# Weights held still in the first products, zero rows in the 64-row products: one kernel for convolution attention, performer attention and a mixture of experts

## The chip, the cores and the metric

The kernel runs on one core of a Trainium2 chip. The metric is the device time of one execution in microseconds (us). Each number given as a time of a kernel is the median of several executions; one further execution was recorded by the hardware profiler, and all rows below come from that one.

## The reference

The input `x` is 8 images of 192 channels on 16 x 16 pixels. Three layers follow each other, everything in float32:

```python
# layer 0: attention along the width, on 24 channels
q, k, v = (einsum('bchw,oc->bohw', x, W) for W in (Wq, Wk, Wv))      # 192 -> 24 channels each
beta = softmax(einsum('bchw,blw->bchl', q, k.reshape(b, 384, 16)))   # l = 24*16 rows
x = gamma * einsum('bchw,oc->bohw', einsum('bchl,blw->bchw', beta, v.reshape(b, 384, 16)), Wc) + x
t = tokens(x)                                                        # 2048 tokens of 192
# layer 1a: performer attention, 12 heads of 16, 16 features a head
k, q, v = layernorm(t) @ kqv_w.T + kqv_b
kp, qp = exp(w k - |k|^2/2), exp(w q - |q|^2/2)
y = (qp @ (kp^T v)) / (qp @ sum(kp));   t = t + y @ proj_w.T + proj_b
# layer 1b: mixture of 8 experts, the best 2 per token
g = top2(softmax(layernorm(t) @ gate_w + gate_b))
t = t + sum_e g_e * (gelu(layernorm(t) @ w1[e] + b1[e]) @ w2[e] + b2[e])
```

## The kernel before, in words

Each of the five engines runs one instruction stream of its own; they meet by semaphores. `schedule()` (L60) writes one list of steps by hand (`qkv`, `vT`, `scores`, ... `gate`, and `cut` and `load` steps for expert weights). TensorE, ScalarE, VectorE and GpSimd each walk through this list and do their own part of each step, so the order on every engine is the order of the list. PSUM banks 0 to 6 form a ring: each product that fills a bank is a job with a number, `claim` takes bank number mod 7 and waits until the job seven before it was read out (`drained`), `filled_bank` waits until a job is filled. Bank 7 collects the attention of layer 0.

The stages are these. First the `qkv` steps, four of them, one for each quarter of the image rows (4 rows x 8 images x 16 columns = 512 pixels): the 192 channels lie on partitions as 128 (`xa`) and 64 (`xb`), and for each image row k the 128 pixels are the stationary operand and the 72 columns of `w0a` and `w0b` move (L1114, L1115), two products into one 72-column slice of a bank. The result stands with pixels on partitions, as the next steps need it: ScalarE copies k and v into `kv0` (L711), VectorE multiplies q by a mask of the image's own rows into `q0` (L838). After the fourth quarter VectorE goes through `prepare_weights` (L818): five small operations that build `feat_a`, `feat_n`, `feat_b` and `wc_g` from loaded tables, after waits for those loads. It stands in VectorE's stream ahead of the maxima of the scores (L848). Then `vT` transposes v, and `scores`, `betaT` and `attn` run the first attention (L1134, L1141, L1158); `attnT`, `t0` bring it to tokens.

The second layer is tiled in 8 token tiles of 256 (and 4 chunks of 512): `stats` (VectorE sums, then GpSimd L662 and L665 for the reciprocal deviation), `z`, `zT`, `kqv`, `feat` (L1225 to L1233: features of k and q; heads 0 to 7 fill 128 rows, heads 8 to 11 the other 64), `kv`, `y` (L1253 with 128 rows, L1254 with 64), `yT`, `proj` (L1272 with 128 rows, L1273 with 64), and again `stats`, `z`, `zT`, `gate`. GpSimd walks the same list; between its parts of `stats` stand the `cut` steps that split the expert weights in two parts each (L632 to L649), six per expert, and SP's loads of the next expert's weights wait for these. Then come the choice of experts on VectorE, and 39 tiles of expert work, which take the second half of the time and which the change does not touch.

SP issues all plain loads in one queue, in the order written (L493 to L526), and then waits for the cuts. GpSimd's first operations are clears (`memset`), then it waits for the weights `kqv_raw` (L582) to split them (L583, L585).

Of the kernel before, what the change touches and what calls it, by code (L numbers as in the profile page):

```python
# [28 lines left out]
HB = H - HA  # L29
AUG = D + 1  # L30
# [29 lines left out]
def schedule():  # L60
# [15 lines left out]
    out = [("qkv", q) for q in range(HH // 4)] + [("vT", 0)] + cuts(0)  # L76
# [80 lines left out]
def fills(step, i):  # L157

    if step in ("scores", "betaT"):
        return [(step, b, i[1]) for b in pair_of(i[0])]  # L160
    if step == "kqv":
        return [(step, i, x) for x in range(3)] + [("v", 2 * i + k, 0) for k in range(2)]
    if step == "feat":
        return [("kf", 2 * i + k, 0) for k in range(2)] + [("qf", i, x) for x in range(2)]
    if step in ("qkv", "vT", "attnT", "t0", "zT", "kv", "y", "yT", "proj", "gate", "warm"):
        return [(step, i, 0)]
    return []


def conv_attn_moe_kernel(nc, x_rows, x_tok, w_qkv0, wc_t, gamma, w_kqv, b_kq, b_v, w_feat, proj_t, proj_b, gate_w,  # L170
# [8 lines left out]
    with ExitStack() as ctx:  # L179
# [83 lines left out]
        kq, at = place(4 * own, "kq", [2, 6, CH])  # L263
        kqv_hi, at = place(at, "kqv_hi", [2, 3 * C], F32R)
# [6 lines left out]
        feat_b, at = place(at, "feat_b", [HB, D])  # L271
# [61 lines left out]
        ld_const = sem("ld_const")  # L333
        ld_wc = sem("ld_wc")
# [25 lines left out]
        feat_w_done = sem("feat_w_done")  # L360
        q0_done = sem("q0_done")
# [60 lines left out]
        def drained(key):  # L422
            step, i, k = key
            if step == "qkv":
                return q0_done, i + 1
# [68 lines left out]
        def _(sp):  # L494
            sp.dma_start(w0a[:], w_qkv0[0:P]).then_inc(ld_w0, 16)
            sp.dma_start(w0b[0:CB], w_qkv0[P:C]).then_inc(ld_w0, 16)
# [21 lines left out]
            sp.dma_start(proj_b_sb[:], proj_b.partition_broadcast(P)).then_inc(ld_bias, 16)  # L518
            sp.dma_start(proj_a[:], proj_t[0:P]).then_inc(ld_proj, 16)
# [184 lines left out]
        def _(act):  # L704
            for step, i in order:
                if step == "qkv":

# [41 lines left out]
                elif step == "feat":  # L749
# [14 lines left out]
                    nc.scalar.activation(qpb[0:CB, i % QQ], ps[0:CB], ACT.Exp).then_inc(qp_done, 1)  # L764
# [49 lines left out]
        def _(dve):  # L814
# [3 lines left out]
            def prepare_weights():  # L818

                dve.wait_ge(ld_feat, 32)  # L820
                dve.wait_ge(ld_const, 48)
# [3 lines left out]
                nc.vector.tensor_tensor(feat_b[0:CB], head_mask[0:CB, 0:HB, 0:D],  # L825
                                        feat_w[0:CB, 1].unsqueeze(1).broadcast_to([CB, HB, D]), ALU.mult).then_inc(feat_w_done, 1)
                nc.vector.tensor_scalar(feat_b[CB:P], head_mask[CB:P, HB:HA, 0:D], -0.5, None, ALU.mult).then_inc(feat_w_done, 1)
# [3 lines left out]
            for step, i in order:  # L831
                if step == "qkv":
# [253 lines left out]
        def _(pe):  # L1086
# [18 lines left out]
            for step, i in order:  # L1105
                if step == "qkv":
# [4 lines left out]
                    ps = claim(pe, (step, i, 0))  # L1111
                    for k in range(4):
                        dst = ps[:, k * 3 * CK:(k + 1) * 3 * CK]
                        mm(dst, xa[:, 4 * i + k], w0a[:], start=True, stop=False)  # L1114
                        ins = mm(dst, xb[0:CB, 4 * i + k], w0b[0:CB], start=False, stop=True)  # L1115
                    ins.then_inc(filled, 1)
                elif step == "vT":
                    pe.wait_ge(ld_const, 48)
# [25 lines left out]
                elif step == "attn":  # L1144
                    p, t = i
                    g = 2 * p // GB
                    if p == 0 and t == 0:
                        pe.wait_ge(v_t_done, 1)
                        pe.wait_ge(pads_done, 2)
# [12 lines left out]
                elif step == "attnT":  # L1162

                    pe.wait_ge(pads_done, 2)
# [48 lines left out]
                elif step == "feat":  # L1213
# [5 lines left out]
                    wb = feat_b[:].rearrange("p h d -> p (h d)")  # L1219
# [13 lines left out]
                    mm(ps[0:CB], wb, x6[:, 5], start=True, stop=True).then_inc(filled, 1)  # L1233
# [239 lines left out]
```

## Time and profile before

| | |
|---|---|
| median of 3 runs | 451.1 us (449.95 to 452.25) |
| the profiled execution | 448.92 us, its span 447.1 us |
| mean granted clock of TensorE | 0.857 of full speed |
| TensorE products | busy 386.5 us, 86% of the span |
| VectorE | 221.1 us, 49% |
| ScalarE | 146.5 us, 33% |
| GpSimd | 183.6 us, 41% |

Busy shares are means over stages with different limits; what bounds a stage is read from the rows of that stage. PE is TensorE's products, PEld its weight loads (which run beside products), DVE is VectorE, ACT ScalarE, POOL GpSimd, SP the queue of loads. A product on float32 operands shows as two records ("x2"). A product's busy time overlaps that of the next one, so what a product costs the stream is read from one row's start to the next row's start. The granted clock is given as a share of 2.4 GHz: 1.00 is 2.4 GHz, 0.50 is 1.2 GHz.

### The profile page before, as it was taken

The page shows a single profiled execution, that of the slowest core. Times are in us where ns is not written, and L with a number is a line of the kernel's source. Part 1 is how long each engine was busy: PE and PEld are TensorE (multiplying, and loading weights), DVE is VectorE, ACT ScalarE, POOL GpSimd, SP SyncE. Part 2 cuts the span into 40 slices and gives each one's busy share as a digit, 9 for nine tenths or more (in the row PEclk, how much of TensorE's full clock was granted, in tenths as well). Part 3 has the DMA queues.
Part 4 walks back from the last instruction along what each step waited for, and adds up shares of the span by engine and source line. Part 5 has one row for each costly group of instructions (what it writes and reads, how often), then busy time and mean ns, then how long its engine had stood idle before and what let it go on. Part 6 is the DMA issues. An engine that isn't in the chain of part 4 may idle for free.

```text
span 447.1 us, 6970 instructions
## 1 busy us (share of the span) xinstructions
PE 386.5 (86%) x2255; PEld 326.2 (73%) x2255; DVE 221.1 (49%) x503; ACT 146.5 (33%) x321; POOL 183.6 (41%) x185
## 2 busy tenths in 40 slices
PE   7989989899999999620549999999999999999625
PEld 4755454687786677520539999999999999999513
DVE  0054466596451387969743344344344344343335
ACT  1135531324422222100024444444434434443113
POOL 1294005159820378889052434434434434412200
PEclk8555988689999999855558999999999999999955
DMA  6934000002410056560020111111111111210076
GB/s 161 246 124 125 1 1 1 0 1 82 125 43 0 8 164 165 152 165 31 0 72 23 52 54 43 51 54 44 51 54 41 51 54 43 51 29 20 28 234 198
DMA packets 26587, 31.79 MB, mean 71 GB/s; under 512 B 6161, under 2 KB 21594, under 8 KB 26554
## 3 DMA queue, kind: packets, MB, share of 16 engines
q1 hardware_dynamic: 22810, 22.39, 17.6%
q0 software_dynamic: 3744, 8.95, 6.7%
q8 instruction: 21, 0.34, 0.3%
q14 instruction: 12, 0.10, 0.1%
HBM read 23.83 MB, written 7.50 MB: 70 GB/s over the span
## 4 chain that ended last, share of the span: by engine, by line
PE 45%; DVE 8%; DMA 3%; issue 1%; POOL 0%; ACT 0%; SPq 0%; ACTq 0%; DVEq 0%; POOLq 0%
PE bank L1367 10%; PE bank L1355 6%; PE bank L1368 5%; PE bank L1339 3%; PE bank L1343 3%; PE bank L1342 3%; PE bank L1344 3%; PE bank L1341 3%; PE bank L1340 3%; PE bank L1320 2%; DVE t_tok L1080 2%; PE bank L1310 2%; DMA y_back<-y_rows 2%; DMA y_rows<-y_sb,to_row 1%; PE bank L1369 1%
## 5 line engine op out<-in xcount | busy, mean ns | idle before, releaser
L688 POOL DMA_INDIRECT y_rows<-y_sb,to_row x39 | 38.5, 986 | 106.1 <-DVE y_sb L1062 102.9
L1054 DVE TENSOR_TENSOR h_lo<-bank,h_hi 128x384 fp32r<-128x384 f32 x78 | 39.9, 553 | 82.3 <-ACT h_hi L795 82.3
L1367 PE MATMUL bank<-w_all,h_hi 128*128 x234 | 71.8, 369 | 0.8 <-DVE y_sb L1062 0.7
L1368 PE MATMUL bank<-w_all,h_lo 128*128 x234 | 58.6, 250 | 0.0
L786 ACT ACTIVATE h_f<-bank 128x384 f32<-128x384 f32 x78 | 38.4, 492 | 50.8 <-PE bank L1344 50.8
L679 POOL DMA_INDIRECT z_in<-z_rows,from_row x39 | 37.9, 973 | 30.9 <-DVE from_row L1022 14.2
L1367 PEld LDWEIGHTS bank<-w_all,h_hi 128*128 128x128 f32 x234 | 44.0, 188 | 1.2 <-issue 1.2
L1368 PEld LDWEIGHTS bank<-w_all,h_lo 128*128 128x128 f32 x234 | 44.7, 191 | 0.0
L778 ACT CAST zs_hi<-bank 128x256 fp32r<-128x256 f32 x39 | 14.6, 375 | 84.9 <-PE bank L1320 84.9
L662 POOL TENSOR_SCALAR var_eps<-mean_var 128x2 f32<-128x2 f32 x16 | 3.9, 246 | 75.8 <-DVE mean_var L880 75.8
L795 ACT CAST h_hi<-bank 128x384 fp32r<-128x384 f32 x78 | 33.4, 486 | 1.5 <-PE bank L1355 1.5
L1062 DVE TENSOR_REDUCE y_sb<-bank 128x192 f32<-128x384 f32 x39 | 21.8, 558 | 23.2 <-PE bank L1369 23.2
L1355 PE MATMUL bank<-ident,h_f 128*128 128x128 f32 x234 | 31.9, 272 | 0.0
L1339 PE MATMUL bank<-w_all,zs_hi 128*128 x78 | 30.2, 388 | 0.5 <-issue 0.5
L1355 PEld LDWEIGHTS bank<-ident,h_f 128*128 128x128 f32 x234 | 27.9, 140 | 1.2
L1344 PE MATMUL bank<-b_hl,expert_row 128*128 128x384 f32 x78 | 26.7, 342 | 0.0
L1340 PE MATMUL bank<-w_all,zs_lo 128*128 x78 | 26.7, 342 | 0.0
L1342 PE MATMUL bank<-w_all,zs_hi 128*128 x78 | 26.6, 341 | 0.0
L1341 PE MATMUL bank<-w_all,zs_hi 128*128 x78 | 26.6, 341 | 0.0
L1343 PE MATMUL bank<-w_all,zs_lo 128*128 x78 | 26.6, 341 | 0.0
L1046 DVE TENSOR_TENSOR zs_lo<-bank,zs_hi 128x256 fp32r<-128x256 f32 x39 | 16.6, 425 | 9.3 <-ACT zs_hi L778 6.9
L649 POOL TENSOR_TENSOR w_all<-w_raw,w_all 128x1152 fp32r<-128x1152 f32 x8 | 21.0, 2620 | 0.4
(201 smaller groups left out, 849.8 us busy)
## 6 DMA issues: line engine op xcount, KB each, us to landing
w_raw<-in_w_dram SPq DMA_DIRECT2D x8, 576.0 KB, 4.2
w_raw<-in_w_dram SPq DMA_DIRECT2D x8, 384.0 KB, 3.5
w_raw<-in_w_dram SPq DMA_DIRECT2D x16, 192.0 KB, 3.9
y_back<-y_rows SPq DMA_DIRECT2D x8, 384.0 KB, 7.7
t_tok<-in_x_tok_dram SPq DMA_DIRECT2D x1, 1536.0 KB, 8.0
z_rows<-z_tok SPq DMA_DIRECT2D x8, 192.0 KB, 2.6
xa<-in_x_rows_dram SPq DMA_DIRECT2D x4, 256.0 KB, 4.3
out_dram<-out_a SPq DMA_DIRECT2D x8, 128.0 KB, 2.0
```

The costliest lines, as they stand in the source:

```text
L688: nc.gpsimd.indirect_dma_start(out=y_rows, out_offset=bass.IndirectOffsetOnAxis(ap=to_row[:, j:j + 1], axis=0), in_=y_sb[:, j % Y_RING], i ...
L786: nc.scalar.activation(h_f[:, j % 2, half * HALF:(half + 1) * HALF], hid_bank(j, half)[:, 0:HALF], ACT.Gelu).then_inc(gelu_done, 1)
L1054: nc.vector.tensor_tensor(h_lo[:, j % 2, three], bank[5 + half][:, 0:HALF].rearrange("p (k t) -> p k t", k=3), h_hi[:, j % 2, three].bitca ...
L1339: mm(dst, hi[:, 0:P], a, start=True, stop=False)
L1340: mm(dst, lo[:, 0:P], a, start=False, stop=False)
L1341: mm(dst, hi[:, 0:P], b, start=False, stop=False)
L1342: mm(dst, hi[:, P:], c, start=False, stop=False)
L1343: mm(dst, lo[:, P:], c, start=False, stop=False)
L1344: mm(dst, expert_row[:, j:j + 1].broadcast_to([P, P]), b12_hl[:, at:at + HALF], start=False, stop=True).then_inc(h_filled, 1)
L1355: ins = nc.tensor.transpose(bank[5 + half][:, k * P:(k + 1) * P], h_f[:, j % 2, f * P:(f + 1) * P], ident[:])
L1367: mm(dst, h_hi[:, j % 2, f], both, start=(f == 0), stop=False)
L1368: mm(dst[:, 0:C], h_lo[:, j % 2, f], both[:, 0:C], start=False, stop=False)
```

## The change

It has two parts.

The first products. The 192 channels are now loaded as 96 and 96. For each quarter the 72 weight columns are the stationary operand and all 512 pixels move: two products (channels 0 to 95 and 96 to 191) into one bank, 72 rows by 512. ScalarE copies this into a new buffer `x3` (three slots), a new step `qkvT` transposes it back in four pieces of 72 x 128, and the old reads by ScalarE and VectorE follow on `qkvT`. The identity and the row masks are loaded between the first and the second quarter of x.

The rows. `proj_bb`, `kv_b` and `feat_b` are cleared at the start on GpSimd and used over all 128 rows (or columns), so that the products of `y`, `proj` and the second q product of `feat` run over 128 instead of 64; ScalarE's exponential of `qpb` covers 128 partitions instead of 64.

```diff
-    out = [("qkv", q) for q in range(HH // 4)] + [("vT", 0)] + cuts(0)
+    out = [("qkv", 0), ("qkv", 1), ("qkvT", 0), ("qkv", 2), ("qkvT", 1), ("qkv", 3), ("qkvT", 2), ("qkvT", 3), ("vT", 0)]
+    out += cuts(0)
...
+        x3, _ = place(at - X3 * CH * 4, "x3", [X3, CH])
-        feat_b, at = place(at, "feat_b", [HB, D])
+        feat_b, at = place(at, "feat_b", [HA, D])
...
-            sp.dma_start(own_rows[:], batches).then_inc(ld_rows, 16)
-                sp.dma_start(xa[:, four].rearrange("c h b -> c (h b)"), x_rows[0:P, cols]).then_inc(ld_x[q], 16)
-                sp.dma_start(xb[0:CB, four].rearrange("c h b -> c (h b)"), x_rows[P:C, cols]).then_inc(ld_x[q], 16)
-            sp.dma_start(ident[:], eye).then_inc(ld_const, 16)
+                sp.dma_start(xa[0:CX, four].rearrange("c h b -> c (h b)"), x_rows[0:CX, cols]).then_inc(ld_x[q], 16)
+                sp.dma_start(xb[0:CX, four].rearrange("c h b -> c (h b)"), x_rows[CX:C, cols]).then_inc(ld_x[q], 16)
+                if q == 0:
+                    sp.dma_start(ident[:], eye).then_inc(ld_eye, 16)
+                    sp.dma_start(own_rows[:], batches).then_inc(ld_rows, 16)
...
+            sp.wait_ge(pads_done, 5)
             sp.dma_start(proj_a[:], proj_t[0:P]).then_inc(ld_proj, 16)
...
+            nc.gpsimd.memset(proj_bb[:], 0.0).then_inc(pads_done, 1)
+            nc.gpsimd.memset(kv_b[:], 0.0).then_inc(pads_done, 1)
+            nc.gpsimd.memset(feat_b[:], 0.0).then_inc(pads_done, 1)
...
+                    ps = filled_bank(act, (step, i, 0))
+                    if i >= X3:
+                        act.wait_ge(filled, JOB["qkvT", i - X3, 0] + 1)
+                    nc.scalar.copy(x3[0:3 * CK, i % X3], ps[0:3 * CK]).then_inc(x3_done, 1)
+                elif step == "qkvT":
...
-                    nc.scalar.activation(qpb[0:CB, i % QQ], ps[0:CB], ACT.Exp).then_inc(qp_done, 1)
+                    nc.scalar.activation(qpb[:, i % QQ], ps[:], ACT.Exp).then_inc(qp_done, 1)
...
+                dve.wait_ge(pads_done, 5)
...
-                        mm(dst, xa[:, 4 * i + k], w0a[:], start=True, stop=False)
-                        ins = mm(dst, xb[0:CB, 4 * i + k], w0b[0:CB], start=False, stop=True)
+                    mm(ps[0:3 * CK], w0a[0:CX], xa[0:CX, four].rearrange("c h b -> c (h b)"), start=True, stop=False)
+                    mm(ps[0:3 * CK], w0b[0:CX], xb[0:CX, four].rearrange("c h b -> c (h b)"), start=False,
+                       stop=True).then_inc(filled, 1)
+                elif step == "qkvT":
+                    pe.wait_ge(x3_done, i + 1)
+                    ps = claim(pe, (step, i, 0))
+                    for k in range(4):
+                        ins = nc.tensor.transpose(ps[:, k * 3 * CK:(k + 1) * 3 * CK], x3[0:3 * CK, i % X3, k * P:(k + 1) * P],
+                                                  ident[0:3 * CK, 0:3 * CK])
...
-                    mm(ps[0:CB], wb, x6[:, 5], start=True, stop=True).then_inc(filled, 1)
+                    mm(ps[:], feat_b[:].rearrange("p h d -> p (h d)"), x6[:, 5], start=True, stop=True).then_inc(filled, 1)
...
-                        ins = mm(ps[:, at + HA * AUG:at + H * AUG], qpb[0:CB, chunk, tok], kv_b[0:CB, i], start=True, stop=True)
+                        ins = mm(ps[:, at + HA * AUG:at + H * AUG], qpb[:, chunk, tok], kv_b[:, i], start=True, stop=True)
...
-                        ins = mm(dst, y_t[CB:P, i % 2, k, P:], proj_bb[CB:P], start=False, stop=True)
+                        ins = mm(dst, y_t[:, i % 2, k, P:], proj_bb[:], start=False, stop=True)
```

On TensorE, at the end of the first products, the stream before reads as follows; `bank3` takes the fourth quarter, `kv0` and `q0` are k, v and q with pixels on partitions, and L1134 are the first scores.

```order
L1114 MATMUL bank3<-w0a,xa 128x72
L1115 MATMUL bank3<-w0b,xb 128x72
L1123 MATMUL bank4<-ident,kv0 128x128 [waits kv0_done,ld_const]
L1123 MATMUL bank4<-ident,kv0 128x128 x2
L1134 MATMUL bank5<-kv0,q0 128x384 [waits q0_done]
L1134 MATMUL bank6<-kv0,q0 128x384
```

In the changed kernel the same place reads as follows; `x3` is the buffer of results with channels on partitions, `ident` the identity.

```order
L1132 MATMUL bank5<-xa,w0a 72x512 [waits ld_x3]
L1133 MATMUL bank5<-xb,w0b 72x512
L1141 MATMUL bank6<-ident,x3 128x72 [waits x3_done]
L1141 MATMUL bank6<-ident,x3 128x72 x3
L1141 MATMUL bank0<-ident,x3 128x72 [waits x3_done]
L1141 MATMUL bank0<-ident,x3 128x72 x3
L1150 MATMUL bank1<-ident,kv0 128x128 [waits x3_done,kv0_done,ld_const]
L1150 MATMUL bank1<-ident,kv0 128x128 x2
L1161 MATMUL bank2<-kv0,q0 128x384 [waits q0_done]
```

Eight products of 72 columns a quarter became two of 512 columns and four transposes, and the transposes of the last two quarters stand behind the last product, the very last one waiting for ScalarE's copy.

On SP, at the head of the queue of loads, before:

```order
L495 DMA w0a<-in_w_qkv_dram 128x72
L496 DMA w0b<-in_w_qkv_dram 64x72
L497 DMA own_rows<-in_batches_dram 128x2
L500 DMA xa<-in_x_rows_dram 128x512
L501 DMA xb<-in_x_rows_dram 64x512
```

And now:

```order
L503 DMA w0a<-in_w_qkv_dram 96x72
L504 DMA w0b<-in_w_qkv_dram 96x72
L507 DMA xa<-in_x_rows_dram 96x512
L508 DMA xb<-in_x_rows_dram 96x512
L510 DMA ident<-in_eye_dram 128x128
L511 DMA own_rows<-in_batches_dram 128x2
```

The first quarter of x moved one place forward; the identity came from behind the last quarter to behind the first, so that the other three quarters stand one place later, and all loads behind x keep their place.

## Rows read from the trace of the kernel before

**Rows 1.** Windows (busy per engine PE, PEld, DVE, ACT, POOL; PE clock; DMA).
```profile
8.00:20.00 12.00, 12.00 (x40) 9.53 (x40) 0.72 (x2) 0.76 (x4) 0.53 (x1) 0.51 0.99 257
35.00:46.00 11.00, 11.00 (x38) 5.38 (x36) 4.08 (x8) 5.62 (x13) 3.24 (x2) 0.51 0.43 127
60.00:80.00 20.00, 16.18 (x73) 8.74 (x72) 13.58 (x41) 2.51 (x5) 5.86 (x11) 0.83 0.00 1
```
**Rows 2.** Timeline of PE, first and last record of first products (start, busy).
```profile
7.31 0.41 PE L1114 MATMUL bank<-w0a,xa 128*128 128x72 f32 x2 [1.45 <-DMA xb<-in_x_rows_dram]
...
26.04 0.70 PE L1115 MATMUL bank<-w0b,xb 64*128 64x72 f32 x2
```
**Rows 3.** Timeline of all engines at the start, SP's issues of loads.
```profile
2.87 0.48 SPq L501 DMA_DIRECT2D xb<-in_x_rows_dram  x1
...
16.39 0.47 SPq L515 DMA_DIRECT2D feat_w<-in_w_feat_dram  x1
```
**Rows 4.** DMA view up to 50 us: KB each, median us from issue to landing.
```profile
xb<-in_x_rows_dram SPq DMA_DIRECT2D x4, 128.0 KB, 4.9
...
feat_w<-in_w_feat_dram SPq DMA_DIRECT2D x1, 4.0 KB, 4.3
```
**Rows 5.** Timelines of POOL, then DVE, around VectorE's preparation of weights.
```profile
20.70 2.61 POOL L585 TENSOR_TENSOR kqv_lo<-kqv_raw,kqv_hi 128x1152 fp32r<-128x1152 f32 x1
...
26.38 2.21 POOL L602 TENSOR_TENSOR b_hl<-b_raw,b_hl 8x960 fp32r<-8x960 f32 x1
...
27.54 1.20 DVE L822 TENSOR_TENSOR feat_a<-head_mask,feat_w 128x128 f32<-128x128 f32 x1
...
29.95 2.15 DVE L848 TENSOR_REDUCE neg_max<-bank 128x1 f32<-128x384 f32 x4
```
**Rows 6.** Waits up to 50 us (total, times, longest): GpSimd ahead of its first cut.
```profile
POOL kqv_hi L583 <- DMA kqv_raw<-in_w_kqv_dram: 16.7, 1, 16.7
```
**Rows 7.** Timeline of ACT, an operation on 512 columns.
```profile
106.72 0.59 ACT L764 ACTIVATE qpb<-bank 64x512 f32<-64x512 f32 x1 [0.41 <-PE bank L1233]
```
**Rows 8.** Timeline of PE, one tile's `y`, `yT` and `proj`.
```profile
161.12 0.40 PE L1253 MATMUL bank<-kv_a,qpa 128*128 128x136 f32 x2
161.44 0.43 PE L1254 MATMUL bank<-kv_b,qpb 64*128 64x68 f32 x2
...
162.60 0.33 PE L1261 MATMUL bank<-ident,y_tok 128*128 128x128 f32 x1
...
163.10 0.49 PE L1272 MATMUL bank<-proj_a,y_t 128*128 128x192 f32 x2
163.52 0.59 PE L1273 MATMUL bank<-proj_bb,y_t 64*128 64x192 f32 x2
...
165.08 0.33 PE L1189 MATMUL bank<-ident,z_tok 128*128 128x128 f32 x1
```
**Rows 9.** Timeline of PE, `feat`: products that all run over 128 rows.
```profile
101.34 0.39 PE L1226 MATMUL bank<-feat_n,kq 128*128 128x128 f32 x2
101.56 0.33 PE L1227 MATMUL bank<-feat_b,kq 128*128 128x64 f32 x2
101.73 0.44 PE L1225 MATMUL bank<-feat_a,kq 128*128 128x128 f32 x2
```
**Rows 10.** Timeline of PE, the q products of `feat` and what follows them.
```profile
118.46 1.08 PE L1230 MATMUL bank<-kq,feat_a 128*128 128x512 f32 x2
...
121.33 0.33 PE L1189 MATMUL bank<-ident,z_tok 128*128 128x128 f32 x1
```
**Rows 11.** Windows over the second layer, columns as in rows 1.
```profile
118.00:150.50 32.50, 32.50 (x184) 22.78 (x183) 9.62 (x25) 10.52 (x18) 6.07 (x5) 1.00 0.14 42
150.50:182.70 32.20, 32.20 (x187) 23.48 (x187) 24.17 (x81) 6.45 (x11) 25.49 (x27) 1.00 0.48 133
152.04:185.87 33.83, 31.87 (x184) 23.08 (x182) 25.79 (x85) 7.17 (x13) 28.45 (x31) 1.00 0.50 139
```
**Rows 12.** Waits from 100 to 190 us: GpSimd for VectorE's sums (total, times, longest).
```profile
POOL var_eps L662 <- DVE mean_var L880: 30.5, 5, 26.6
```

More of the change, by code:

```diff
@@ L29 @@
 HB = H - HA
+CX = C // 2
+X3 = 3
 AUG = D + 1
@@ L164, in fills @@
         return [("kf", 2 * i + k, 0) for k in range(2)] + [("qf", i, x) for x in range(2)]
-    if step in ("qkv", "vT", "attnT", "t0", "zT", "kv", "y", "yT", "proj", "gate", "warm"):
+    if step in ("qkv", "qkvT", "vT", "attnT", "t0", "zT", "kv", "y", "yT", "proj", "gate", "warm"):
         return [(step, i, 0)]
@@ L333, in conv_attn_moe_kernel @@
         ld_const = sem("ld_const")
+        ld_eye = sem("ld_eye")
         ld_wc = sem("ld_wc")
@@ L360, in conv_attn_moe_kernel @@
         feat_w_done = sem("feat_w_done")
+        x3_done = sem("x3_done")
         q0_done = sem("q0_done")
@@ L424, in drained @@
             if step == "qkv":
+                return x3_done, i + 1
+            if step == "qkvT":
                 return q0_done, i + 1
@@ L820, in prepare_weights @@
                 dve.wait_ge(ld_feat, 32)
-                dve.wait_ge(ld_const, 48)
+                dve.wait_ge(ld_const, 32)
+                dve.wait_ge(pads_done, 5)
                 nc.vector.tensor_tensor(feat_a[:], head_mask[:, :, 0:D],
@@ L824, in prepare_weights @@
                 nc.vector.tensor_scalar(feat_n[:], head_mask[:, :, 0:D], -0.5, None, ALU.mult).then_inc(feat_w_done, 1)
[L825 removed]
+                nc.vector.tensor_tensor(feat_b[0:CB, 0:HB], head_mask[0:CB, 0:HB, 0:D],
                                         feat_w[0:CB, 1].unsqueeze(1).broadcast_to([CB, HB, D]), ALU.mult).then_inc(feat_w_done, 1)
[L827 removed]
+                nc.vector.tensor_scalar(feat_b[CB:P, 0:HB], head_mask[CB:P, HB:HA, 0:D], -0.5, None, ALU.mult).then_inc(feat_w_done, 1)
                 dve.wait_ge(ld_wc, 32)
@@ L831, in _ @@
             for step, i in order:
-                if step == "qkv":
+                if step == "qkvT":
                     if i == 0:
@@ L1111, in _ @@
                     ps = claim(pe, (step, i, 0))
+                    four = slice(4 * i, 4 * i + 4)
+                    mm(ps[0:3 * CK], w0a[0:CX], xa[0:CX, four].rearrange("c h b -> c (h b)"), start=True, stop=False)
+                    mm(ps[0:3 * CK], w0b[0:CX], xb[0:CX, four].rearrange("c h b -> c (h b)"), start=False,
+                       stop=True).then_inc(filled, 1)
+                elif step == "qkvT":
+                    if i == 0:
+                        pe.wait_ge(ld_eye, 16)
+                    pe.wait_ge(x3_done, i + 1)
+                    ps = claim(pe, (step, i, 0))
                     for k in range(4):
-                        dst = ps[:, k * 3 * CK:(k + 1) * 3 * CK]
-                        mm(dst, xa[:, 4 * i + k], w0a[:], start=True, stop=False)
-                        ins = mm(dst, xb[0:CB, 4 * i + k], w0b[0:CB], start=False, stop=True)
+                        ins = nc.tensor.transpose(ps[:, k * 3 * CK:(k + 1) * 3 * CK], x3[0:3 * CK, i % X3, k * P:(k + 1) * P],
+                                                  ident[0:3 * CK, 0:3 * CK])
                     ins.then_inc(filled, 1)
                 elif step == "vT":
-                    pe.wait_ge(ld_const, 48)
+                    pe.wait_ge(ld_const, 32)
                     pe.wait_ge(kv0_done, 2 * (HH // 4))
@@ L1148, in _ @@
                         pe.wait_ge(v_t_done, 1)
-                        pe.wait_ge(pads_done, 2)
+                        pe.wait_ge(pads_done, 5)
                     if 2 * p % GB == 0 and t == 0 and g:
@@ L1162, in _ @@
                 elif step == "attnT":
-                    pe.wait_ge(pads_done, 2)
+                    pe.wait_ge(pads_done, 5)
                     pe.wait_ge(attn_done, i + 1)
@@ L1218, in _ @@
                     wa, wn = feat_a[:].rearrange("p h d -> p (h d)"), feat_n[:].rearrange("p h d -> p (h d)")
-                    wb = feat_b[:].rearrange("p h d -> p (h d)")
+                    wb = feat_b[:, 0:HB].rearrange("p h d -> p (h d)")
                     x6 = kq[:, i % 2]
```

4 lines of the change are left out of this document (2 added, 2 removed).

## The prediction

> **What bounds the kernel now.** I read the windows first, then TensorE's timeline stage by stage, then the waits of the other engines. In the first stage the reader is to see TensorE busy without a gap and yet at half clock: 12.00 of 12.00 us at a granted 0.51, the 1.2 GHz level [rows 1]. The first products run from 7.31 to 26.74 us [rows 2]; 32 products of 72 columns take 19.4 us, 0.61 each; the first record, 0.41, is still at the high level, the last, 0.70, at the low. The low level lasts on through the scores up to 46 us [rows 1]. From 118 to 182.7 us TensorE is busy in every microsecond at 1.00 [rows 11], so there the stream of products is the bound. But in the later half of it GpSimd is close behind: 28.45 of 33.83 us busy [rows 11], and it waited for VectorE's sums only 30.5 - 26.6 = 3.9 us in that window (the one wait of 26.6 us is the one that ends at its start) [rows 12]. The experts behind it are not touched.
>
> **Part 1, the first products.** A quarter was 8 products of 72 columns; it is now 2 products of 512 columns and 4 transposes. Three float32 products of 512 columns take 121.33 - 118.46 = 2.87 us at 2.4 GHz, 0.96 each [rows 10]; I take 0.92 for ones that follow each other, 1.84 a quarter, or twice that, 3.7, at 1.2 GHz. The four transposes I take at half a float32 product of 128 columns, 0.22 [rows 9], so 0.45 a quarter at the high level, 0.9 at the low.
>
> Loads: before, x's first quarter was issued up to 2.87 and freed TensorE at 7.31 [rows 2, 3]. It moves one place of about 0.5 us forward, to about 6.8. Four issues later, at 2.4 + 4 x 0.5 = 4.4, stands the second quarter's second half, which with 4.9 us to landing [rows 4] is there at about 9.3; the others come before they are needed. At the high level: first quarter 6.8 to 8.6, second 9.3 to 11.2, and with transposes between, the fourth ends at about 16; ScalarE's copy of 512 columns adds 0.6 [rows 7], the last transposes, two copies and VectorE's mask some 1.5: q and v are done at about 18, against 27.5 before. At the low level all through: 6.8 + 4 x 3.7 + 4 x 0.9 + 0.6 + 1.5, which is 27, a gain of under 1 us.
>
> What is late next is not TensorE. VectorE must go through the preparation of weights ahead of the first maximum, and that waits for `feat_w`: issued at 16.39, 4.3 us to landing, so 20.7 [rows 3, 4]. SP's queue up to there has the same loads and bytes, so I leave it there; any clock that lets TensorE finish by then gives the same time. Before, the preparation began at 27.54 and the first maximum at 29.95, 2.4 us [rows 5]. Of these `feat_a` took 1.20 and ended at 28.74, just behind GpSimd's 2.21 us subtraction that ended at 28.59 [rows 5]: I read it as held up by it. At 20.70 GpSimd starts a like subtraction, of 2.61 us, up to 23.31 [rows 5], and `feat_a` arrives in that very moment. So I let `feat_a` end at 23.4, add the 1.2 us of the other four operations and 0.2 for small casts of GpSimd that now stand beside them: first maximum at 24.8, a gain of 29.95 - 24.8 = **5.1 us**. Ends: with no holding up, 20.7 + 1.5, a gain of 7.7; held until the 2.21 us subtraction is through as before, a gain of 0. I take 5.1, since the two rows are of the same pair of operations.
>
> Here the Trainium skill speaks against the change ("SBUF — State Buffer", section "SBUF: two separate sides"): VectorE and GpSimd share one port pair, whichever starts first has it for its whole instruction and the other is fully blocked. The trace agrees: 28.74 against 28.59. By the rule the sum is the same 5.1 if the subtraction starts first, and about 2 us better if the load lands just ahead of it.
>
> From the first maximum on the order is as before: TensorE will have filled all its banks and stood idle, so I expect the same low level through the scores and no further gain; at the high level that stage would give back up to some 2 us more.
>
> Costs at nothing: three clears on GpSimd, which is idle for 16.7 us there [rows 6]; SP's wait for them (it stands behind `feat_w`, issued at 16.39); four copies on ScalarE, which has 0.76 us of work in 12 [rows 1], only the last one on the path and counted; the exponential on 128 instead of 64 partitions, the columns being the same 512.
>
> **Part 2, the rows.** One tile's `y` takes 162.60 - 161.12 = 1.48 us for two products of 136 and two of 68 columns, its `proj` 165.08 - 163.10 = 1.98 for four of 192 columns [rows 8]. Where all products run over 128 rows, 128 columns take 0.22 and 64 columns 0.17 [rows 9]. By these, 136 columns are 0.23, 68 columns 0.17 to 0.22 (I take 0.22), 192 columns 0.33. So `y` is 0.90 and `proj` 1.32 when no product changes the number of rows: 0.58 and 0.66 a tile less. A zero row costs nothing by this, as columns set the time: 64 rows by 192 columns took 0.5 [rows 8], more than 128 rows should. The three q products of a chunk, 2.87 [rows 10], become 4 x 0.22 = 0.88 each, 2.64: 0.23 a chunk. Ends: 0 if the surplus is not from the change of rows, and the full values.
>
> Where it counts: TensorE is the bound up to tile 0's `proj` at about 150.5. Ahead of that lie `y` of tiles 0 to 2, `proj` of tile 0 and all four chunks: 3 x 0.58 + 0.66 + 4 x 0.23 = **3.3 us**. Behind it lie five `y` and seven `proj`, 5 x 0.58 + 7 x 0.66 = 7.5 us. But GpSimd's cuts stand between its parts of the statistics, in a fixed order, and it has only 3.9 us of waiting to give [rows 12]. I let 0.6 of it stay in the first step, where TensorE also has a `kv` step, so **3.3 us**, and GpSimd is late next: TensorE then idles some 0.6 us a step. The cuts behind that stage and the loads they free move with it.
>
> **Sum.** 5.1 + 3.3 + 3.3 = 11.7 us, against the profiled execution's own 448.92: 437.2. The runs lie 1.0 (the lowest) to 3.3 above that execution, the median 2.2; I add about 1 and forecast **438 us**.
>
> **Rivals.**
> 1. GpSimd does not bind, and the whole 7.5 us counts, 4.2 more: 434; with `feat_a` not held up, 432. For it: a part of GpSimd's busy time may be itself waiting for VectorE. Against: its order is fixed and the waits are only 3.9 us. Chance 0.17.
> 2. The first stage gives nothing: the clock stays at 1.2 GHz, as it did with TensorE fully busy [rows 1], or the preparation is held up to the end. 438 + 5.1 = 443. For it: from 8 us on a busy TensorE kept the low level. Against: any mix of levels that ends by 20.7 is enough, and the warm-up products of 384 columns, ahead of the first ones, had left the high level [rows 2]. Chance 0.12.
> 3. The rows bring nothing, the change doesn't do what it says: 438 + 6.6 = 444.6. For it: I see no 64-row product between two others of its kind, so the surplus could belong to these addresses. Against: the products over 128 rows beside it [rows 9]. Chance 0.07. The Trainium skill ("TensorEngine Tiling (Array Packing)", section "Tiling Modes") counts 64 rows as a mode of two tiles that can work in parallel, which padding would give up; it also says, under "Key Properties" in that section, that changing the mode drains TensorE. No row here shows two 64-row products side by side; the 0.5 us for 192 columns fits the draining.
> 4. Slower: with TensorE no longer full from 118 to 186 us, the granted clock falls there. The work left is 32.50 + 32.20 - 10.8 = 53.9 us at 2.4 GHz [rows 11]; each us of it at the low level costs one more. From 10.8 + 5.1 = 16 us of it at 1.2 GHz on, everything is lost; with half of it, 27 us, the time is 438 + 11.7 + 11 = 461. For it: with 16.18 of 20 us busy the clock was 0.83 [rows 1]. Against: the idle pieces would be 0.6 us each, and a TensorE at half clock is the bound again and full. Chance 0.04.
>
> **How the numbers follow.** The forecast has 0.60 and a range of its own of 434 to 442; the rivals have 0.17, 0.12, 0.07 and 0.04. A range of 431 to 446 holds the forecast, rival 1 and rivals 2 and 3. Within 0.5% (about 2.3 us, what a measurement of this kernel can tell from no change) lies only a sum of rivals 2 and 3, about 0.02; slower is rival 4 and what I have not seen, 0.04; faster 0.94.
>
> **What would show it.** Step 1: the first products' records of 512 columns 0.46 us apart at clock 1.00, `feat_a` starting near 20.7 and ending near 23.4, the first maximum near 24.8, and TensorE idle ahead of the first `betaT`. Step 2: `proj`'s products 0.33 apart, `y` 0.9 a tile. Step 3: tile 0's statistics on GpSimd about 8.4 us earlier than 152.04, those of tile 7 about 11.7 earlier, and no wait of GpSimd for VectorE's sums between. The forecast is wrong if the waits of GpSimd there stay at 3.9 us, if the first maximum comes before 23 or after 27, or if the clock in the padded stage is under 1.00.

## The result, and the profile after

| | before | after |
|---|---|---|
| median of all executions | 451.4 us (449.95 to 452.25) | 436.1 us (434.35 to 438.82) |
| the profiled execution, its span | 448.92, 447.1 us | 438.82, 436.5 us |
| mean granted clock of TensorE | 0.857 | 0.860 |
| TensorE products | 386.5 us, 86% | 369.4 us, 85% |
| VectorE | 221.1 us, 49% | 225.6 us, 52% |
| GpSimd | 183.6 us, 41% | 185.5 us, 42% |

The ratio is 0.967 (0.9611 to 0.9728). A second set of the two kernels gave 436.2 against 449.8 us, ratio 0.9681 (0.9552 to 0.981). The ratios leave out every execution more than 1.5% above the fastest of its kernel in the same set, while the medians hold all, so a ratio can differ from the quotient of two medians. The forecast was 438, the sum of its steps 11.7 us; the two profiled executions are 10.1 us apart and the medians 15.3. One and the same kernel differs by some 10 us from execution to execution here, and its mean granted clock with it (the kernel before beside e1: 442.31 us at 0.871, 453.02 at 0.851); the profiled one was the slowest of the four behind the 436.1. So I compare stretches of the trace below, and totals only by ratios or medians.

The first products, PE (start, busy, line, operation):

```profile
6.46 1.35 PE L1132 MATMUL bank<-xa,w0a 96*72 96x512 f32 x2
7.66 1.02 PE L1133 MATMUL bank<-xb,w0b 96*72 96x512 f32 x2
8.51 1.02 PE L1132 MATMUL bank<-xa,w0a 96*72 96x512 f32 x2
...
15.02 0.47 PE L1141 MATMUL bank<-ident,x 72*128 72x72 f32 x4 [0.42 <-ACT x L723]
16.00 0.52 PE L1150 MATMUL bank<-ident,kv 128*128 128x128 f32 x3 [0.52 <-issue]
16.45 3.36 PE L1161 MATMUL bank<-kv,q 32*128 32x384 f32 x14
26.38 1.64 PE L1161 MATMUL bank<-kv,q 32*128 32x384 f32 x2 [6.57 <-ACT scores_e L741]
```

In the kernel before, the first products ended past 26 us [rows 2]; now q is complete and the scores begin at 16.45. The products follow each other in 0.86 us. Then TensorE has filled its banks and idles for 6.57 us. Who keeps it waiting, from DVE's timeline and then POOL's:

```profile
21.51 0.29 DVE L841 TENSOR_TENSOR feat_a<-head_mask,feat_w 128x128 f32<-128x128 f32 x1 [5.14 <-DMA feat_w<-in_w_feat_dram]
21.72 2.63 DVE L843 TENSOR_SCALAR feat_n<-head_mask 128x128 f32<-128x128 f32 x1
...
25.12 2.39 DVE L867 TENSOR_REDUCE neg_max<-bank 128x1 f32<-128x384 f32 x5
```

```profile
21.53 2.73 POOL L598 TENSOR_TENSOR kqv_lo<-kqv_raw,kqv_hi 128x1152 fp32r<-128x1152 f32 x1
```

VectorE waits 5.14 us for `feat_w`, and then `feat_n` lasts 2.63 us, until GpSimd's subtraction is through; the first maximum comes at 25.12, in [rows 5] it was 29.95.

The windows, columns as in [rows 1]:

```profile
8.00:20.00 12.00, 10.87 (x47) 4.87 (x45) 1.43 (x4) 4.01 (x13) 0.00 (x0) 0.89 0.85 233
60.00:80.00 20.00, 16.75 (x59) 8.10 (x59) 11.83 (x38) 2.24 (x4) 7.00 (x12) 0.67 0.01 1
140.00:160.00 20.00, 19.27 (x136) 17.00 (x135) 14.14 (x46) 5.64 (x10) 12.37 (x14) 1.00 0.34 96
160.00:180.00 20.00, 14.16 (x92) 12.12 (x90) 19.40 (x50) 4.10 (x7) 18.59 (x19) 0.86 0.62 175
```

In the first, the clock is 0.89 instead of 0.51. In the second it is 0.67 instead of 0.83 [rows 1]: the first sign of a loss. In the last, TensorE is idle for 5.84 us, and VectorE and GpSimd are the full ones.

One tile's `y` and `proj` on PE, to be held against [rows 8]:

```profile
141.42 1.02 PE L1260 MATMUL bank<-kq,feat_b 128*128 128x512 f32 x2
142.28 0.40 PE L1280 MATMUL bank<-kv_a,qpa 128*128 128x136 f32 x2
142.51 0.33 PE L1281 MATMUL bank<-kv_b,qpb 128*128 128x68 f32 x2
...
143.14 0.28 PE L1288 MATMUL bank<-ident,y_tok 128*128 128x128 f32 x1
...
143.58 0.49 PE L1299 MATMUL bank<-proj_a,y_t 128*128 128x192 f32 x2
143.91 0.49 PE L1300 MATMUL bank<-proj_bb,y_t 128*128 128x192 f32 x2
...
144.88 1.87 PE L1271 MATMUL bank<-v_aug,kp 128*128 128x136 f32 x13
```

`y` takes 0.86 us (1.48 before), `proj` 1.30 (1.98), the third q product ahead of them 0.86. Last, GpSimd's waits (total, times, longest) from 146 to 178 us:

```profile
POOL var_eps L675 <- DVE mean_var L899: 22.9, 2, 22.5
POOL w_all L645 <- DMA w_raw<-in_w_dram: 0.5, 1, 0.5
```

The 22.5 us end where the stage begins; in it GpSimd waits 0.4 us for VectorE, where it was 3.9 [rows 12].

### The profile page after: what moved, and what is told of

Read it like the earlier page. It is cut to its first block, busy times and chain, and to the rows that moved or that the text cites. A ratio compares the mean times of both kernels' runs of the same rounds, so it can differ in the third digit from the quotient of the medians.

```text
span 436.5 us, 6917 instructions
## 1 busy us (share of the span) xinstructions
PE 369.4 (85%) x2223; PEld 315.9 (72%) x2223; DVE 225.6 (52%) x503; ACT 148.2 (34%) x325; POOL 185.5 (42%) x188
## 4 chain that ended last, share of the span: by engine, by line
PE 46%; DVE 8%; DMA 3%; issue 1%; POOL 0%; ACT 0%; SPq 0%; ACTq 0%; DVEq 0%; POOLq 0%
PE bank L1394 10%; PE bank L1382 6%; PE bank L1395 5%; PE bank L1366 3%; PE bank L1370 3%; PE bank L1369 3%; PE bank L1368 3%; PE bank L1371 3%; PE bank L1367 3%; PE bank L1347 2%; DVE t_tok L1099 2%; PE bank L1337 2%; DMA y_back<-y_rows 1%; DMA y_rows<-y_sb,to_row 1%; PE bank L1396 1%
## 5 line engine op out<-in xcount | busy, mean ns | idle before, releaser
L1065 DVE TENSOR_TENSOR zs_lo<-bank,zs_hi 128x256 fp32r<-128x256 f32 x39 | 16.5, 424 | 9.1 <-ACT zs_hi L796 6.6
```

## The experiments

Starts in each kernel's profiled execution, in us: the first maximum (M), the first `t0` (T), the first `kqv` (K), VectorE's sums for the second statistics of tile 0 and tile 7 (V0, V7: `mean_var`), GpSimd's part of the same two (S0, S7), the first expert product (X), and the span.

| kernel | M | T | K | V0 | V7 | S0 | S7 | X | span |
|---|---|---|---|---|---|---|---|---|---|
| before | 29.95 | 61.92 | 82.05 | 151.65 | 183.27 | 152.04 | 184.85 | 231.91 | 447.1 |
| after | 25.12 | 56.88 | 80.30 | 146.21 | 174.40 | 146.60 | 176.10 | 224.03 | 436.5 |
| after_once_more | 24.82 | 56.56 | 79.98 | 145.89 | 175.64 | 146.28 | 177.63 | 227.09 | 440.6 |
| e1_first_products | 25.32 | 57.27 | 80.73 | 147.55 | 179.16 | 147.94 | 180.75 | 228.34 | 441.7 |
| e2_rows_only | 30.69 | 62.22 | 82.34 | 148.06 | 176.82 | 148.44 | 178.53 | 225.36 | 440.9 |
| e3_weights_later | 17.12 | 49.29 | 69.43 | 135.18 | 164.84 | 135.57 | 166.83 | 213.39 | 426.1 |
| e4_cuts_earlier | 24.20 | 58.14 | 78.27 | 143.72 | 170.23 | 146.50 | 171.33 | 218.05 | 431.4 |
| e5_rows_grouped | 29.87 | 63.91 | 84.04 | 152.28 | 181.11 | 152.66 | 182.82 | 229.51 | 444.0 |
| e6_gap_filled | 23.94 | 56.55 | 73.13 | 135.29 | 163.46 | 135.68 | 165.46 | 213.72 | 427.8 |
| e7_split_later | 21.55 | 55.47 | 75.59 | 141.03 | 170.11 | 141.42 | 171.82 | 219.62 | 432.1 |
| e8_cuts_without_rows | 23.98 | 55.72 | 79.14 | 149.02 | 180.64 | 150.35 | 181.54 | 228.15 | 441.1 |
| c1_both_moves | 17.28 | 49.13 | 65.67 | 127.81 | 154.32 | 130.60 | 155.41 | 201.97 | 415.9 |
| c2_moves_and_fill | 17.10 | 53.51 | 70.44 | 133.54 | 160.04 | 136.32 | 161.14 | 207.77 | 421.0 |

**One part alone.** The first products without the zero rows (all row hunks of the diff undone), and the zero rows on the kernel before:

```diff
-                        ins = mm(dst, y_t[:, i % 2, k, P:], proj_bb[:], start=False, stop=True)
+                        ins = mm(dst, y_t[CB:P, i % 2, k, P:], proj_bb[CB:P], start=False, stop=True)
```

> Only the first part of the change, on the kernel before; y, proj and the second q product keep 64 rows. My theory: the first maximum comes near 25.1 us as in the full change (29.95 before), but TensorE gives a part of these 4.8 us back between 58 and 73 us at 1.2 GHz, so that tile 0's second statistics on GpSimd start 1.5 to 3 us ahead of 152.04. With GpSimd's cuts and TensorE as before from there, the time is 1.5 to 3.5 us under the kernel before (ratio 0.992 to 0.997). Rival A, the parts simply add as in the prediction (5.1 for this one): 5 us under, ratio 0.989. Rival B, the first stage gives nothing behind the attention: ratio 0.998 to 1.002.

> Only the second part, on the kernel before; the first products are as before. My theory: y 0.90 and proj 1.32 a tile, 3.3 us less up to tile 0's second statistics (148.7 instead of 152.04), then 3.3 us less up to tile 7's, as GpSimd and VectorE have no more to give: 6.6 us under the kernel before, and perhaps 1 to 3 more where TensorE's clock at the experts' start differs; ratio 0.979 to 0.987. Rival A, the two parts help each other (each hides something of the other): under 4 us, ratio over 0.991. Rival B, the rows alone carry nearly all of the 15 us that the medians show: ratio under 0.975.

e1: median 443.7 us against 449.4, ratio 0.9888 (0.9702 to 1.0075), which alone separates nothing. In the trace M is 4.6 us earlier and S0 4.1, where I expected 1.5 to 3: the expected loss is there (3.3 us between T and K), but from K to S0 it took 67.2 us instead of 70.0, with the clock at 0.97 instead of 0.86 in the first 30 of them, and so the total came out as rival A has it. e2: median 440.9, ratio 0.9863 (0.9699 to 1.0028). S0 is 3.6 us earlier, although M came 0.7 later, and S7 6.3. The medians' differences, 5.7 and 8.4, add to 14.1, so the medians show neither that the parts help each other nor that they hinder each other.

**What holds the first maximum.** Two edits of the changed kernel: VectorE's five operations behind the third pair's maxima, and GpSimd's subtraction behind VectorE's five operations.

```diff
 # e3_weights_later, VectorE
-                    if i == HH // 4 - 1:
-                        prepare_weights()
...
+                    if i == (2, LT - 1):
+                        prepare_weights()
 # e7_split_later, GpSimd ahead of kqv_lo
+            pool.wait_ge(wc_done, 1)
```

> The changed kernel with VectorE's five preparing operations moved behind the maxima of the third pair. My theory (the load of feat_w and GpSimd's subtraction, not the products, set the first maximum): the first maximum comes near 17.3 us instead of 25.1, TensorE's idle time of 6.6 us ahead of the first betaT goes, and tile 0's tokens (first t0 at 56.9) come 4 to 8 us earlier. How much of it reaches the end hangs on the clock from 58 to 73 us: 2 to 7 us under the changed kernel, so a ratio to the kernel before of 0.952 to 0.964. Rival A, the first maximum is held by the copies and masks of q or by the clock: it stays above 22 us and the ratio stays at 0.967. Rival B, the gain is there but the clock takes all of it back ahead of 100 us: first maximum 17.3, ratio 0.965 to 0.969.

> The changed kernel in which GpSimd's subtraction kqv_lo (2.7 us) waits until VectorE's five preparing operations are through. My theory (the subtraction holds up VectorE's feat_n): feat_n takes under 0.3 us instead of 2.63, the first maximum comes near 22.8 us instead of 25.1, still set by the load of feat_w at 21.5. Rival A (feat_n is slow by itself or waits for something else): feat_n keeps over 2 us, first maximum 25.1. Rival B (other GpSimd work or ScalarE holds it up as well): between, 23.5 to 24.8.

e3: median 428.3 us, 7.8 under the changed kernel by the medians. Its ratio, 0.9624 (0.9523 to 0.9725), is only 0.005 under that of the changed kernel, some 2 us, and the intervals overlap. In the trace T is 7.6 us earlier and S0 11.0, but 3.3 of the 11.0 are a shorter stretch between T and K (see below). VectorE of e3, then of e7:

```profile
17.12 3.35 DVE L865 TENSOR_REDUCE neg_max<-bank 128x1 f32<-128x384 f32 x7 [1.03 <-PE bank L1161]
```

```profile
20.50 0.29 DVE L842 TENSOR_TENSOR feat_a<-head_mask,feat_w 128x128 f32<-128x128 f32 x1 [4.61 <-DMA feat_w<-in_w_feat_dram]
20.71 0.22 DVE L844 TENSOR_SCALAR feat_n<-head_mask 128x128 f32<-128x128 f32 x1
...
21.55 3.79 DVE L868 TENSOR_REDUCE neg_max<-bank 128x1 f32<-128x384 f32 x8
```

In e3 the maximum waits for the product, as it should. In e7 `feat_n` falls from 2.63 to 0.22 us with nothing changed but what GpSimd does at that moment; the operation itself was never slow. The load was 1.0 us earlier in e7 (20.50 instead of 21.51), so that its first maximum, 3.6 us earlier, holds 2.6 of the subtraction and 1.0 of the load. Only 1.4 of these 3.6 us are left at T; where the rest went is not shown. e7 ran once, in 434.3 us.

**What binds behind tile 0's statistics.** In the list of steps, eight cuts more (the expectations count nine) ahead of tile 0's statistics and one instead of two between statistics; once with the zero rows and once without.

```diff
+        if s == 11:
+            got[0:0] = later[:12]
+            later = later[12:]
-        for at in (len(got) // 2, len(got) + 1):
+        for at in ((len(got) // 2, len(got) + 1) if not 11 <= s <= 18 else (len(got) + 1,)):
```

> The changed kernel with 9 more of GpSimd's cuts ahead of tile 0's second statistics, in the 22.5 us in which GpSimd waits there, and one cut between two statistics instead of two. My theory (GpSimd's cuts, by their own time and by holding up VectorE's z, bound the stage behind tile 0's second statistics): from tile 0's to tile 7's statistics 26.5 to 28 us instead of 30.54, z without parts of over 1 us, the time 2.5 to 4 us under the changed kernel, ratio to the kernel before 0.958 to 0.962. Rival A, VectorE's own work is the bound there (it was busy for 19.40 of 20 us): the stage stays at 29.5 to 30.5 us, ratio 0.965 to 0.968. Rival B, TensorE's clock falls ahead of tile 0's second statistics or the earlier cuts hold up VectorE: tile 0's statistics come later than 146.6, ratio 0.966 to 0.972.

> The first part of the change and the earlier cuts, but without the zero rows (y, proj and the second q product keep 64 rows). A control on the stage behind tile 0's second statistics: from the start of tile 0's to the start of tile 7's it took 32.81 us in the kernel before, 29.50 in the changed one, 24.83 with rows and earlier cuts. My theory (without the rows TensorE bounds that stage and GpSimd only with them): 32 to 33 us, as without the earlier cuts. Rival (GpSimd's cuts and what they hold up on VectorE bound the stage in either kernel): 27 to 31 us.

e4: median 432.75 us (426.25 to 433.28) against 449.36; no interval is given for it. e8 ran once, in 443.4 us. From S0 to S7, start to start: 32.81 before, 29.50 after, 30.09 in e2, 24.83 in e4, 31.19 in e8. But the last two of these have a late start in them. In e4, VectorE's sums of tile 0 are ready at 144.0 and GpSimd, still busy with the cuts moved there, takes them up at 146.50; in e8 it is 1.0 us late, in the other kernels without this move 0.1. VectorE's sums of tile 0 and 7 and GpSimd's part of tile 0 in e4, then the two sums in e8:

```profile
143.72 0.30 DVE L902 BATCH_NORM_AGGREGATE mean_var<-bn 128x2 f32<-128x6 f32 x2
...
170.23 0.30 DVE L902 BATCH_NORM_AGGREGATE mean_var<-bn 128x2 f32<-128x6 f32 x2
...
146.50 0.22 POOL L678 TENSOR_SCALAR var_eps<-mean_var 128x2 f32<-128x2 f32 x1
```

```profile
149.02 0.30 DVE L897 BATCH_NORM_AGGREGATE mean_var<-bn 128x2 f32<-128x6 f32 x2
...
180.64 0.30 DVE L897 BATCH_NORM_AGGREGATE mean_var<-bn 128x2 f32<-128x6 f32 x2
```

So the stage is better read from V0 to V7: 31.62 us before, 31.61 in e1 and 31.62 in e8; 28.19 after and 29.75 in after_once_more; 26.51 in e4. GpSimd's waits in e4's stage, and then VectorE's `z` in it; below that, `z` in the changed kernel:

```profile
POOL var_eps L678 <- DVE mean_var L902: 5.9, 5, 2.0
```

```profile
164.57 0.67 DVE L915 TENSOR_SCALAR z_tok<-t_tok,mean_var,rstd 128x192 f32<-128x192 f32 x2
...
167.52 0.67 DVE L915 TENSOR_SCALAR z_tok<-t_tok,mean_var,rstd 128x192 f32<-128x192 f32 x2
```

```profile
154.04 1.83 DVE L912 TENSOR_SCALAR z_tok<-t_tok,mean_var,rstd 128x192 f32<-128x192 f32 x2
...
177.17 3.60 DVE L912 TENSOR_SCALAR z_tok<-t_tok,mean_var,rstd 128x192 f32<-128x192 f32 x2
```

So with the rows the cuts were the bound, by their own time and by holding up `z`; which share is whose is not separated. Five of e4's eight pairs of `z` take 0.65 to 0.67 us and three 1.30 to 1.92; in the changed kernel two take 0.65 to 0.67 and six 0.90 to 3.60. With the cuts spread, the stage takes 1.7 to 3.2 us less than in the changed kernel and 31.62 - 26.51 = 5.1 less than before, of the 7.5 that TensorE saves there. By the starts that my expectations name, S0 and S7, e4's 24.83 and e8's 31.19 both lie under their ranges; from V0 to V7 e4 lies at the lower end of its range, and e8 shows the same time as the kernel before. Without the rows the move brings nothing there, so TensorE bounded that stage in the kernel before. What shows next in e4 is a wait for VectorE: from 146 to 172 us TensorE waits 2.6 us in all for `z`, and VectorE is busy for 23.37 of the 24.83 us from S0 to S7.

The changed kernel's own stage is not one number. Its two profiles differ by 1.6 us from V0 to V7 (1.9 from S0 to S7), and the difference is a wait of GpSimd for a load of expert weights, here from after_once_more:

```profile
156.22 0.82 POOL L645 CAST w_all<-w_raw 128x768 fp32r<-128x768 f32 x1 [1.59 <-DMA w_raw<-in_w_dram]
```

In the first profile the loads kept GpSimd waiting for only 0.5 us in all. Why this load came later is not shown.

**Is it the change of rows?** The kernel before, without zero rows, with `y` and `proj` in an order in which TensorE changes between 128 and 64 rows twice in a step instead of four times (`proj`'s first token block as it was):

```diff
+                        else:
+                            mm(dst, y_t[CB:P, i % 2, k, P:], proj_bb[CB:P], start=True, stop=False)
+                            ins = mm(dst, y_t[:, i % 2, k, 0:P], proj_a[:], start=False, stop=True)
```

> The kernel before without any zero rows; only the order of its products changes: in y the two products over 128 rows stand first and the two over 64 behind them, in proj the second token block takes the 64-row product first. So TensorE changes between 128 and 64 rows twice in a step instead of four times. My theory (the surplus of 0.58 and 0.66 us a step is the change of rows, some 0.15 us each): y 1.19 instead of 1.48, proj 1.65 instead of 1.98, tile 0's second statistics 1.2 us earlier, 3 to 5 us in all, ratio 0.989 to 0.993. Rival A (a product over 64 rows, or at these addresses, is slow by itself): y and proj unchanged within 0.05, ratio 0.998 to 1.002. Rival B (two 64-row products side by side run at once): y under 1.1.

Ratio 0.9879 (0.9789 to 0.9968). PE of e5, one `y`, `yT` and `proj`:

```profile
156.36 0.63 PE L1253 MATMUL bank<-kv_a,qpa 128*128 128x136 f32 x4
156.92 0.66 PE L1257 MATMUL bank<-kv_b,qpb 64*128 64x68 f32 x4
157.51 0.33 PE L1264 MATMUL bank<-ident,y_tok 128*128 128x128 f32 x1
...
158.00 0.49 PE L1276 MATMUL bank<-proj_a,y_t 128*128 128x192 f32 x2
...
159.69 0.27 PE L1189 MATMUL bank<-ident,z_tok 128*128 128x128 f32 x1
```

From K to S0 e5 takes 1.4 us less than the kernel before (1.2 expected), but S0 itself comes 0.6 later, since T was 2.0 later. `y` takes 1.15 us and `proj` 1.69, against 1.48 and 1.98 with four changes and 0.86 and 1.30 with none: about half of the surplus goes with half of the changes, with the same 64-row products at the same addresses. That is 0.14 to 0.20 us for each change at 2.4 GHz. A product over 64 rows that is slow by itself can't be the cause of the half that went; that the other half belongs to the two changes left fits, but has no run of its own without the zero rows. It agrees with what the Trainium skill says ("TensorEngine Tiling (Array Packing)", section "Tiling Modes", "Key Properties"), that changing the mode drains TensorE. Rival B is out as well; its ground, that 64-row tiles run in parallel, is in the same section, but `y`'s two grouped products lie on the same 64 rows, so tiles on different rows were not tried.

**The clock between T and K.** What the change gained ahead of T (5.04 us) had shrunk to 1.75 at K. Four more warm-up products (128 x 384, on zeros) in TensorE's idle 1.54 us ahead of the first `t0`, and the changed kernel itself once more:

```diff
-WARM = (4, 2, 1, 1)
+WARM = (4, 2, 1, 1, 4)
...
-            ("t0", 0), ("betaT", (last, 2)), ("betaT_copy", (last, 2)), ("t0", 1), ("stats", (0, 0))]
+            ("warm", 3), ("t0", 0), ("betaT", (last, 2)), ("betaT_copy", (last, 2)), ("t0", 1), ("stats", (0, 0))]
```

> The changed kernel with four more warm-up products (128 x 384, on zeros) in TensorE's idle 1.5 us ahead of the first t0. It tests what the clock does from 58 to 73 us, where the profile of the changed kernel shows 13 us at 1.2 GHz, the one of the kernel with earlier cuts 7 us with the same program there. My theory (the clock falls in answer to that gap): no stretch at 0.50 between 58 and 73 us, kqv of chunk 0 starts 2 to 5 us ahead of 80.3, ratio to the kernel before 0.957 to 0.963. Rival (the fall is not tied to that gap): a stretch of 7 to 13 us at 0.50 stays there, ratio 0.964 to 0.972.

> The changed kernel itself, unaltered, beside the same runs of the kernel before as the kernel above. It tests whether its profiled execution (438.8 us, 13 us at 1.2 GHz between 58 and 72 us) stands for it. My theory (the length of that stretch differs from execution to execution of one program): executions between 429 and 440 us, and the stretch in this profile may be 7 us as well as 13; where it is 7, chunk 0's kqv starts near 78 us instead of 80.3; ratio to the kernel before 0.965 to 0.975. Rival (the stretch belongs to the program): 12 to 14 us again, kqv at 80 to 81, executions within 436 to 440.

e6: median 430.9 us, ratio 0.963 (0.9485 to 0.9776), at the edge of my range and within the interval of the changed kernel, so the total does not decide. In the trace K comes 7.2 us earlier than in the changed kernel and S0 10.9, as the clock stays at 1.00 behind K as well. The windows of e6 and of after_once_more:

```profile
60.00:80.00 20.00, 16.75 (x97) 11.71 (x94) 15.98 (x44) 5.57 (x9) 7.64 (x12) 1.00 0.00 0
```

```profile
60.00:80.00 20.00, 16.76 (x61) 8.29 (x60) 12.12 (x38) 2.23 (x4) 7.32 (x12) 0.67 0.00 0
```

From T to K the same work takes three different times: 23.4 us in the changed kernel, both times, in e1 and in e8; 20.1 in the kernel before, e2, e3, e4, e5 and e7; 16.5 to 16.9 in c1, e6 and c2. The two attention steps on PE in it show why (after, before, e6):

```profile
60.18 4.05 PE L1185 MATMUL bank<-beta_t,v_t 128*32 128x384 f32 x12
...
67.02 4.05 PE L1185 MATMUL bank<-beta_t,v_t 128*32 128x384 f32 x12
```

```profile
65.64 4.05 PE L1158 MATMUL bank<-beta_t,v_t 128*32 128x384 f32 x12
71.17 2.13 PE L1158 MATMUL bank<-beta_t,v_t 128*32 128x384 f32 x12
```

```profile
59.04 2.13 PE L1185 MATMUL bank<-beta_t,v_t 128*32 128x384 f32 x12
62.59 2.13 PE L1185 MATMUL bank<-beta_t,v_t 128*32 128x384 f32 x12
```

Both at 1.2 GHz, one, or none. The step from 20.1 to 23.4 is the 3.3 us that the changed kernel lost. My expectation that its second profile might show the shorter stretch was not met; but e4 and e7, with the same instructions in that stretch, have it. The profiles sort by one thing: in the four of 23.4 us the clock falls 1.4 to 1.6 us behind T and stays at 1.2 GHz for 13.7, in the six of 20.1 us it falls 0.5 to 1.2 us behind T and stays there for 6.8. What sets that moment is open, and no edit moved it alone. That the clock falls because of the gap is not settled either: with it the clock fell in ten of eleven profiles, but in c1, which has it, it did not; without it there was no such fall in either of two, only a short one in c2, some 15 us behind T.

**Both moves together**, and with the gap filled:

> The changed kernel with both moves: VectorE's preparing operations behind the third pair's maxima, and GpSimd's cuts spread as in the kernel with earlier cuts. My theory (two separate limits, one in the first stage and one behind tile 0's second statistics): first maximum 17.1, statistics of tile 0 near 135.5 and of tile 7 near 160.5, time 428.3 less 4 to 6: 422 to 424.5 us, ratio to the kernel before 0.935 to 0.948. Rival (with the first stage shorter, the 9 earlier cuts no longer fit ahead of tile 0's statistics and push these back): statistics of tile 0 after 138, time 426 or more.

> Both moves of the kernel c1_both_moves, and the four warm-up products in TensorE's idle 1.5 us ahead of the first t0. In the profiled execution of c1_both_moves the clock stayed at 1.00 past that gap (417.79 us); five other executions of it took 423 to 425.6 us. My theory (whether the clock falls behind the gap is chance, and filling it takes the chance away): nearly all executions at 416 to 420 us, the low clock gone from 40 to 100 us in the profile, ratio to the kernel before 0.928 to 0.940. Rival A (the fall is not tied to the gap): executions spread as in c1_both_moves, median 422 to 425, ratio 0.943 to 0.950. Rival B (the fill itself costs, as it holds up the first t0): median over 425.

c1: median 424.0 us (417.8 to 425.6), ratio 0.949 (0.9388 to 0.9592), just over the range that I gave it. c2: median 422.8 (421.5 to 426.4), ratio 0.9468 (0.9386 to 0.9551). The two moves add up, as M is at 17.28 in c1 and 17.10 in c2, and V0 to V7 takes 26.51 and 26.50; c1's rival is out. Of c2 its rival A holds: the fill did not bring 416 to 420 us, c2 is no faster than c1 by what the medians can tell, though its low clock between T and K was all but gone (16.9 us). In its profile the scores ran longer at 1.2 GHz than in c1's (M to T 36.4 us against 31.9): one low stretch went and another was longer. Both beat the changed kernel, by 12 and 13 us by the medians, and by 8 to 9 by the ratios.

## Why the prediction was right, and where not

- **The first products** were as worked out: 0.86 us a product (0.92 taken), no wait for x's later quarters, q done at 16.4 (18 taken), `feat_w` late next. That the clock would be high followed from the warm-up products, and the window shows 0.89.
- **The first maximum** came at 25.12 instead of 24.8, but by another operation. I let `feat_a` be held until 23.4. `feat_w` landed at 21.5 (20.7 taken), `feat_a` started 0.02 us ahead of the subtraction and was through in 0.29, and `feat_n` behind it took 2.63, until 24.35, where the subtraction had ended at 24.26. The size of the hold-up was right, the operation wrong. The Trainium skill ("SBUF — State Buffer", section "SBUF: two separate sides") has the sharper form: who starts first keeps the shared port, and on VectorE's side it is needed only by operations in a two-port mode or with two inputs from SBUF. The trace agrees, here with GpSimd and then VectorE of the changed kernel from 152 us:

```profile
152.32 2.64 POOL L662 TENSOR_TENSOR w_all<-w_raw,w_all 128x1152 fp32r<-128x1152 f32 x1
```

```profile
152.70 0.55 DVE L962 TENSOR_TENSOR t_tok<-bank,t_tok 128x384 f32<-128x384 f32 x1
153.28 0.62 DVE L896 BATCH_NORM_STATS2 bn<-t_tok 128x6 f32<-128x192 f32 x2
153.82 0.30 DVE L899 BATCH_NORM_AGGREGATE mean_var<-bn 128x2 f32<-128x6 f32 x2
```

  These three went on beside the cut; only the `z` at 154.04, shown above, was held, to 1.83. That `feat_n` and `z` run in such a mode no row shows; only that they were held. By the prediction's own sentence on that rule, a load landing just ahead should have been worth 2 us; it was worth nothing, as the next operation was caught in its place.
- **The step that failed** is "from the first maximum on the order is as before ... no further gain". The order was as before up to T (5.04 us), but the clock from T to K was not, and 3.3 us went back. So tile 0's statistics on GpSimd came 5.4 us earlier and not 8.4, tile 7's 8.75 and not 11.7. The prediction had priced the stretch behind T at nothing, although [rows 1] has a clock of 0.83 from 60 to 80 us, so that it falls there in the kernel before too. Why it stayed low for longer in the changed kernel is open.
- **The rows** measured what the sum has: `y` 0.86 (0.90 taken), `proj` 1.30 (1.32), q products 0.86 for the third (0.88); 3.6 us up to S0 in e2 (3.3 taken).
- **GpSimd as the next bound** was right, its size partly luck: S0 to S7 fell by 32.81 - 29.50 = 3.3 us, the number taken, and GpSimd's waits for VectorE by 3.5, but in the second profile of the same kernel it fell by only 1.5, because of a wait for a load that the prediction did not have. e4 brought the gain to 5.1 (V0 to V7), not to the whole 7.5. Rival 1, that GpSimd does not bind, is out; its doubt that GpSimd's busy time hides a wait for VectorE is half true the other way round: VectorE's busy time hid waits for GpSimd.
- **The sum** of 11.7 stood against 10.1 between the two profiled executions. It came near partly by luck, as misses offset each other: 3.3 us lost between T and K and 0.9 between S7 and X, and 2.7 us gained behind X (212.5 us to the span's end, before 215.2), where nothing was predicted. The "about 1" that I added for the scale of the medians had the wrong sign: the profiled execution of the changed kernel lies above its median, that of the kernel before below.
- Rivals 2, 3 and 4 are out: M moved, the rows moved, and the clock in the padded stage was 1.00 until TensorE ran out of work; the 0.86 of the last window is behind that.

## What to carry to other kernels

When an engine is sped up, look for what stands in order ahead of its consumers: here a preparation whose result was first needed 35 us later held back the first maximum by 8.0 us. Moving it was worth 7.8 us by the medians, some 2 by the ratios, whose intervals overlap. A fixed order on an idle engine is a bound in waiting: GpSimd waited 22 us and then had no time, and the same cuts a little earlier raised what that stage gains from 1.9 to 3.4 us to 5.1, of the 7.5 that the padding saves on TensorE. Measure such a stage from a start that the edit doesn't delay: from GpSimd's own late start the 5.1 read as 8.0. Before pricing small products, see where neighbours change the number of rows: 0.14 to 0.20 us went with each change, and the zero rows showed no cost here.

## What the runs showed of the hardware that I had not expected

A VectorE operation of 0.22 us took 2.63 because of a GpSimd subtraction, and `z` of two operations up to 3.60 instead of 0.67; a busy VectorE of 19.40 in 20 us was partly one that waited. And the granted clock of the same instructions after the same 1.54 us of idle time differed between profiles: no fall, 6.8 or 13.7 us at 1.2 GHz, and with them 16.5 to 23.4 us for the same work, which is more than most of the steps that were predicted.
